# One front stage for a cross-attention kernel: Q and K planes kept on chip, all values projected ahead of the attention

**Profile.** The page is one execution under the profiler, slowest core; times in us unless marked ns, Lnnn a source line. Parts: engine busy times, 40 slices in busy tenths (PEclk is TensorE's granted clock), DMA queues, the critical chain, the costliest instruction groups (busy, mean ns, idle before and its releaser), DMA issues. The chain is left out here.

```text
span 982.9 us, 24957 instructions
## 1 busy us (share of the span) xinstructions
PE 653.1 (66%) x7907; PEld 557.7 (57%) x7908; DVE 613.0 (62%) x1733; ACT 514.0 (52%) x1011; POOL 341.1 (35%) x398
## 2 busy tenths in 40 slices
PE   1261599999976451038699599706777724599977
PEld 1130588898965341037699599704565611277766
DVE  1292366777768741018588388615665839889987
ACT  1182466676752131017588488603445309888864
POOL 6351244444446177759300000067770700000000
PEclk9997699999985555559799799956878555599999
DMA  6489498999907252134122022122220011000002
GB/s 64 95 279 166 113 107 99 104 112 108 108 6 213 73 159 74 51 101 141 55 67 67 24 66 66 30 69 65 67 63 0 1 33 59 0 1 0 0 22 64
DMA packets 104326, 73.54 MB, mean 75 GB/s; under 512 B 17712, under 2 KB 97728, under 8 KB 104128
## 3 DMA queue, kind: packets, MB, share of 16 engines
q1 hardware_dynamic: 97184, 59.20, 32.0%
q0 software_dynamic: 6064, 13.19, 5.1%
q10 hardware_dynamic: 1008, 0.26, 0.1%
HBM read 45.10 MB, written 24.99 MB: 71 GB/s over the span
## 5 line engine op out<-in xcount | busy, mean ns | idle before, releaser
L1299 POOL DMA_INDIRECT attend_rows<-ys_dram,build_slot x64 | 64.1, 1001 | 185.2 <-POOLq L115 166.7
L1207 ACT ACTIVATE experts_gated<-experts_g_ps,build_gb 102x256 f32<-102x256 f32 x156 | 64.7, 466 | 103.0 <-PE experts_g_ps L1179 103.0
L582 POOL TENSOR_TENSOR attend_split<-attend_probs,attend_split 128x512 bf16<-128x512 f32 x64 | 72.9, 1159 | 97.9 <-ACT attend_probs L720 97.9
L1240 DVE SCALAR_TENSOR_TENSOR experts_z<-experts_u_ps,build_ub,experts_gated 102x256 f32<-102x256 f32 x156 | 68.0, 478 | 20.3 <-issue 10.2
L952 POOL DMA_INDIRECT xs_dram<-build_XHL,build_slot x64 | 61.5, 960 | 37.2 <-issue 19.2
L1179 PE MATMUL experts_g_ps<-experts_xt,part_WG 128*102 128x256 bf16 x468 | 68.2, 285 | 1.5 <-issue 1.3
L1166 PE MATMUL experts_xt_ps<-build_identB,experts_xs 128*128 128x128 bf16 x156 | 16.1, 230 | 77.3 <-issue 77.3
L1191 PE MATMUL experts_y_ps<-part_WD,experts_hh 102*128 x936 | 62.6, 224 | 6.9 <-issue 3.9
L1179 PE MATMUL experts_u_ps<-experts_xt,part_WU 128*102 128x256 bf16 x468 | 66.6, 280 | 0.0
L1226 DVE COPY experts_xt<-experts_xt_ps 128x512 bf16<-128x512 bf16 x39 | 16.2, 415 | 76.9 <-PE experts_xt_ps L1166 76.9
L1191 PEld LDWEIGHTS experts_y_ps<-part_WD,experts_hh 102*128 102x128 bf16 x936 | 58.0, 100 | 9.4 <-issue 8.1
(11 more groups left out here) (291 smaller groups left out, 1826.5 us busy)
## 6 DMA issues: line engine op xcount, KB each, us to landing
part_K<-k_dram SPq DMA_DIRECT2D x96, 128.0 KB, 5.6
part_Q<-q_dram SPq DMA_DIRECT2D x96, 64.0 KB, 5.0
xs_dram<-route_zeros SPq DMA_DIRECT2D x13, 384.0 KB, 5.1
experts_xs<-xs_dram SPq DMA_DIRECT2D x39, 128.0 KB, 2.4
ys_dram<-experts_ys SPq DMA_DIRECT2D x39, 128.0 KB, 1.9
q_dram<-project_q_split SPq DMA_DIRECT2D x8, 512.0 KB, 2.9
k_dram<-project_k_split SPq DMA_DIRECT2D x8, 512.0 KB, 4.0
experts_w<-in_L_ffn_w_dram POOLq DMA_DIRECT2D x16, 256.0 KB, 3.4
```

What stands on the lines that cost most here:

```text
L582: pool.tensor_tensor(by_half(split[w][:, 1, :], bank), by_bank(probs[:, bank, :]), by_half(split[w][:, 0, :], bank), ALU.subtract).then_in ...
L1207: last = act.activation(gated[j][:, c * ST:(c + 1) * ST], g_ps[j][0:R0, c * ST:(c + 1) * ST], ACT.Identity, bias=one(T.gb[:, ds(e, 1), j * ...
L1240: last = dve.scalar_tensor_tensor(z[j][:, c * ST:(c + 1) * ST], u_ps[j][0:R0, c * ST:(c + 1) * ST], one(T.ub[:, ds(e, 1), j * HC + c:j * H ...
L1299: pool.indirect_dma_start(rows[g % 2][:, t, k, :], None, T.ys_dram[:, :], bass.IndirectOffsetOnAxis(ap=T.slot[:, k, g * G + t:g * G + t + ...
```

**Old kernel.**

| | us |
|---|---|
| median of 3 runs (lowest, highest) | 986.95 (984.33, 986.98) |
| profiled execution: its own time | 984.66 |
| profiled execution: span of the trace | 982.9 |
| PE busy, matmul | 653.1 (66%) |
| VectorE busy | 613.0 (62%) |
| ScalarE busy | 514.0 (52%) |
| GpSimd busy | 341.1 (35%) |
| mean granted clock of TensorE | 0.804 of full speed |

**Computes.**

```python
def attn(q, k, v):                     # q = layernorm(x), k = v = ctx
    qh = heads(q @ Wq.T + bq); kh = heads(k @ Wk.T + bk); vh = heads(v @ Wv.T + bv)
    scores = einsum('bhid,bhjd->bhij', qh, kh)
    t = einsum('bhid,rd->bhir', qh, w_rel)
    bias = take_along_axis(t, i + j)   # row r = i + j of w_rel
    p = softmax((scores + bias) / sqrt(8))
    return concat(einsum('bhij,bhjd->bhid', p, vh)) @ Wo.T + bo
x = x + attn(layernorm(x), ctx, ctx)
x = x + ffn0(layernorm(x)); x = x + attn1(ctx, ctx, layernorm(x)); x = x + ffn1(layernorm(x))
```

**Modification.** The three stages become one stage, `front`, without barriers inside. Q and K planes stay on chip (`q_planes`, `k_planes`), and the attention's operands are loaded from there, into three buffers in place of two. K planes are stored without their zeros: the zeros are set once in the buffers, and 12 loads a group fill only the owned rows, in runs of 64 elements, beside 6 loads of Q. The values of all batches are projected and split group by group, right after the context's transposes, into `V_all` (36 KB a partition). `Wrel` is made by two VectorE operations instead of 12 DMAs. Context and `x` are loaded ahead of the relative weights; the second layer's weights, small biases and constants are prepared in the middle or at the end of the projection. The addition of the output bias moves into the attention, pair by pair. Scratch tiles share space with the attention's buffers.

```diff
+BUFS = 3
...
-    for par in range(2):
-        for s in range(3):
-            row = par * 48 + s * 16
-            sp.dma_start(T.Q[v][row:row + 16, :, :],
-                         T.q_dram[2 * TERM_HIGH[s] + par, :, ds(g * AT, AT)]
-                         .rearrange("(hp r) t -> r hp t", r=16)).then_inc(T.planes_in[v], 16)
-            sp.dma_start(T.K[v][row:row + 16, :, :],
-                         T.k_dram[TERM_W[s], :, ds(g * 2 * AT, 2 * AT)]
-                         .rearrange("(hp r) t -> r hp t", r=16)).then_inc(T.planes_in[v], 16)
-def project0(nc, I, T):
+    for s in range(3):
+        for par in range(2):
+            row = s * 32 + par * 16
+            sp.dma_start(T.Q[v][row:row + 16, :, :], T.q_planes[:, 2 * TERM_HIGH[s] + par, ds(g * AT, AT)])\
+                .then_inc(T.planes_in[v], 16)
+            for h2 in range(2):
+                sp.dma_start(T.K[v][row + h2 * DK:row + (h2 + 1) * DK, :, :, h2, :],
+                             T.k_planes[h2 * 64:h2 * 64 + 64, TERM_W[s], ds(g, 1), :]).then_inc(T.planes_in[v], 16)
+LOADS = 6 + 12
...
-def project0(nc, I, T):
...
+def front(nc, I, T):
...
+        Wrel = a.sb("Wrel", [QROWS, SEQ // 2, 2, SEQ], BF16)
+        wrel_rows = a.sb("wrel_rows", [QROWS, P], BF16)
+        wrel_in = a.sb("wrel_in", [P, 2, DK])
+        wrel_rep = a.sb("wrel_rep", [P, 3, 2, 2, DK])
+        sel = a.sb("sel", [48, HP, 2, SEQ], BF16)
+        T.Q = Q = [a.sb(f"Q{v}", [QROWS, HP, AT], BF16) for v in range(BUFS)]
+        T.K = K = [a.sb(f"K{v}", [QROWS, HP, 2 * AG, 2, SEQ], BF16) for v in range(BUFS)]
+        T.q_planes = q_planes = a.sb("q_planes", [P, 4, NT], BF16)
+        T.k_planes = k_planes = a.sb("k_planes", [P, 2, AGROUPS, AT], BF16)
+        V_all = a.sb("V_all", [P, 2, HP, BATCH, 2, DK + 1], BF16)
+        halves = a.sb("halves", [P, 2])
...
+        def value(g, part, h2):
+            return V_all[:, part, :, 2 * G * g:2 * G * (g + 1), h2, 0:DK]
+        def made(h2):
+            return banks[:, :, :].rearrange("p k (b hp h d) -> p hp (k b) h d", hp=HP, h=2, d=DK)[:, :, :, h2, :]
...
-                        sp.dma_start(T.q_dram[:, :, ds(g * GT, GT)].rearrange("n p t -> p n t"), q_split[w][:, :, :])\
-                            .then_inc(planes_out[w], 16)
...
+                def group(g):
+                    at_least(sp, ct_done, g - 1)
+                    sp.dma_start(cx[g % 2], c_d[:, g * G:(g + 1) * G, :]).then_inc(c_in[g], 16)
+                    sp.dma_start(T.X[:, g * G:(g + 1) * G, :], x_d[:, g * G:(g + 1) * G, :]).then_inc(x_in[g], 16)
+                group(0)
+                for par in range(2):
+                    sp.dma_start(wrel_in[:, par, :], I["L0_xattn_w_rel"][par:par + P, :]).then_inc(rel_in, 16)
...
+                group(4)
+                group(5)
+                sp.wait_ge(k_zero, 1)
+                sp.wait_ge(q_low, 2)
+                sp.wait_ge(k_low, 1)
+                load_planes(sp, T, 0, 0)
+                group(6)
+                group(7)
+                sp.wait_ge(k_zero, 2)
+                load_planes(sp, T, 1, 1)
+                sp.wait_ge(k_zero, 3)
+                sp.wait_ge(q_low, 4)
+                sp.wait_ge(k_low, 2)
+                load_planes(sp, T, 2, 2)
+                sp.dma_start(T.gb0[:, :], I["L0_ffn_gate_b"].partition_broadcast(P)).then_inc(T.bias_in, 16)
+                sp.dma_start(T.db0[:, :, :], I["L0_ffn_down_b"].partition_broadcast(P)).then_inc(T.bias_in, 16)
+                sp.wait_ge(q_low, 2 * GROUPS)
+                sp.wait_ge(k_low, GROUPS)
+                def load(g, v):
+                    sp.wait_ge(st_ready, 2 * AG * (g - BUFS + 1))
+                    load_planes(sp, T, g, v)
+                load(BUFS, 0)
+                with sp.Fori(0, (AGROUPS - BUFS - 1) // BUFS) as it:
+                    for n in range(BUFS + 1, 2 * BUFS + 1):
+                        load(it * BUFS + n, n % BUFS)
...
+                def double(g):
+                    pool.wait_ge(ct_copied, g + 1)
+                    at_least(pool, v_done, g)
+                    pool.tensor_copy(twice, T.ctxT[:, g * GT:(g + 1) * GT].rearrange("p (b j) -> p b j", j=SEQ).unsqueeze(2)
+                                     .to_broadcast([P, 2 * G, 2, SEQ])).then_inc(doubled, 1)
+                ln.root(pool, 0, 0)
+                pool.memset(q_planes[:, :, 0:NT // 4].bitcast(F32), 0.0).then_inc(q_zero, 1)
+                pool.wait_ge(q_zero, 1)
+                pool.memset(V_all[64:P, 1, :, :, 0, 0:DK].rearrange("p hp b d -> p (hp b) d"), 0.0).then_inc(v_set, 1)
+                pool.wait_ge(v_set, 2)
...
+                        x = flat2(T.X[:, ds(p - 2, 1), :])
+                        pool.tensor_tensor(x, x, T.bo0[:, :], ALU.add).then_inc(biased, 1)
...
+                        pe.wait_ge(doubled, g + 1)
+                        for b in range(2 * G):
+                            last = pe.matmul(banks[:, b // 4, b % 4 * P:(b % 4 + 1) * P],
+                                             twice[:, b, :, :].rearrange("p h j -> p (h j)"), T.WT[:, 2, :],
+                                             start=True, stop=True)
+                        last.then_inc(v_done, 1)
...
-                def values(p, u):
-                    pe.wait_ge(cg_ready, p + 1)
-                    at_least(pe, v_ready, 2 * p)
-                    for b in range(2):
-                        last = pe.matmul(v_ps[:, b * P:(b + 1) * P],
-                                         cg[u % 2][:, b, :, :], T.WT[:, 2, :], start=True, stop=True)
-                    last.then_inc(v_done, 1)
...
-                    if live(p):
-                        values(p, u)
...
+                        act.activation(k_planes[:, 0, 2 * g:2 * g + 2, :], k_ps[:, :].rearrange("p (a t) -> p a t", a=2),
+                                       ACT.Identity, bias=T.bcol[:, 1:2]).then_inc(k_high, 1)
...
+                        for h2 in range(2):
+                            act.activation(value(g, 0, h2), made(h2), ACT.Identity, scale=halves[:, h2:h2 + 1]).then_inc(v_high, 1)
...
-                        act.wait_ge(v_done, q + 1)
-                        at_least(act, pv_done, q - 1)
-                        for h2 in range(2):
-                            act.copy(value(w, 0, h2), made(h2)).then_inc(v_high, 1)
...
+                            dve.tensor_tensor(value(g, 1, h2)[rows], made(h2)[rows], value(g, 0, h2)[rows], ALU.subtract)\
+                                .then_inc(v_low, 1)
...
+                        for h2 in range(2):
+                            dve.tensor_scalar(Wrel[:, :, h2, :], windows(wrel_rows[:, :]), T.owns[0:QROWS, h2:h2 + 1], None,
+                                              ALU.mult).then_inc(rel_ready, 1)
...
-                        dve.wait_ge(v_high, 2 * q + 2)
-                        at_least(dve, pv_done, q - 1)
-                        for h2 in range(2):
-                            dve.tensor_tensor(value(w, 1, h2), made(h2), value(w, 0, h2), ALU.subtract).then_inc(v_ready, 1)
...
-STAGES = ((prepare, project0, attend0),
+STAGES = ((front,),
```

More of the change, by code:

```diff
@@ L120, in windows @@
     return bass.AP(tensor=row.tensor, offset=row.offset, ap=[row.ap[0], (2, SEQ // 2), (1, SEQ)])
[L123 to L168, removed]
-                for par in range(2):
-                    for s in range(3):
-                        for h2 in range(2):
[L172 to L246, removed]
-                    if kind in ("small", "gates"):
-                        continue
-                    dve.wait_ge(high_done, n + 1)
-                    out, src = result(kind, ring[n % 4], e, 1)
-                    high, _ = result(kind, ring[n % 4], e, 0)
-                    dve.tensor_tensor(out, src, high, ALU.subtract).then_inc(low_done, 1)
-                dve.wait_ge(iotas, 3)
-                dve.tensor_scalar(T.row_i[:, :], T.row_i[:, :], DK, None, ALU.bitwise_and).then_inc(owned, 1)
-                dve.wait_ge(owned, 2)
-                dve.tensor_scalar(T.owns[:, 0:1], T.row_i[:, 0:1], 0.0, None, ALU.is_equal)
-                dve.tensor_scalar(T.owns[:, 1:2], T.row_i[:, 1:2], 0.0, None, ALU.is_gt)
-                dve.tensor_copy(T.iotaB[:, :], T.iota_i[:, :])
-                dve.tensor_copy(T.iotaP[:, :], T.iota_p[:, :])
-                for n, bo in enumerate((T.bo0, T.bo1)):
-                    dve.wait_ge(fold_turned, n + 1)
-                    dve.tensor_copy(bv_t[:, n, :], fold[n][:, 0:P]).then_inc(fold_copied, 1)
-                    dve.wait_ge(folded, n + 1)
-                    dve.tensor_tensor(bo[:, :], bo[:, :], fold[n][:, P:2 * P], ALU.add)
@@ L347, in project0, with steps @@
         x_d = I["x"].rearrange("b s d -> (b s) d").rearrange("(n p) d -> p n d", p=P)
         c_d = I["ctx_1024"].rearrange("b s d -> (b s) d").rearrange("(n p) d -> p n d", p=P)
+        BEFORE = 3 * SEQ // 8
+        PAIRS, PEELED = BUFS * AG, 8
+        LATE = GROUPS + 2
+        def steps(eng, step):
+            for p in range(PEELED):
```

(188 more changed lines are left out.)

434 lines of the change are left out of this document (215 added, 219 removed).

**Effect.** Run time went up by 1.4%.

| | before | after |
|---|---|---|
| median of four runs, us | 986.97 | 1001.11 |
| ratio (95% interval) | | 1.0137 (1.0093 to 1.018) |
| span of the trace, us | 982.9 | 1000.7 |
| first score transpose of the attention, us | 111.29 | 77.32 |
| last score transpose, us | 284.33 | 299.18 |

The kernel is 1.4% slower. The part ahead of the attention became 34.0 us shorter, the attention 48.8 us longer, the rest 3.0 us longer: together the 17.8 us by which the span grew. The wait of 28.3 us for the attention's first matmul and the Wrel copies are gone.

What follows compares the result with a forecast made beforehand. Before the attention it took transfers, not an engine, as the bound; inside, PE was nearly full. Terms: -20.6 - 28.3 + 22 - 4 = -31 us, giving 956 us, range 925 to 1080.

Steps and rivals of the forecast that it cites:

- Ahead of the attention: Front of the kernel: Wrel copies gone -20.6 us, wait for the attention's first matmul gone -28.3, value matmuls moved in +22.
- In the attention: Attention's 32 pairs: removing the value matmuls brings the maxima's subtraction about 0.13 us earlier a pair, -4 us in all.
- The reasoning that VectorE's shift, not PE, would then set the pair: Attention pair: the maxima's subtraction waits for VectorE's shift, so removing 0.68 us of value matmuls gains only about 0.13 us.
- The way to end slower that the forecast named: Attention's K loads: at 1.72 us each, 20.6 us a group against 10.8 of work, kernel near 1075 us; slower 0.38.
- The break-even that the forecast put near 15 us a group: Attention's K loads: queue time a group, near 15 us, at which the change would neither gain nor lose.

**Why the prediction was wrong.**

The forecast was 956 us and faster; measured were 1001.11 us, 1.4% slower than 986.97 us. The time lay inside the range of 925 to 1080, but that is no merit of the mechanism: the range was wide because of the K loads, and another cause made the kernel slower. The direction was wrong.

**The main cause: the weighing matmuls' operand address came from a register.** The values of all batches lie in one tile, and in the loop PE must find those of its pair by the loop's counter. The 24 matmuls that weigh the values of a pair take 0.77 us with fixed addresses and about 2.05 us so, and the transposes behind them run at half the clock. The attention took 221.9 us from its first to its last score transpose, against 173.0 before. With a fixed value address alone (the values of six fixed pairs are read) the changed kernel took 983.02 us in place of 1001.11; with the attention's steps unrolled, so that all addresses are fixed, 973.19 us, 1.1% faster than the kernel before. The old kernel with nothing but the large tile and its register address took 1040.64 us; of the 55 us more, 42.5 lie in the attention, and 11.2 ahead of it, where the larger tile is cleared. So the sign of the result is this cost. The forecast had no term for it: it saw the matmuls of the values go and didn't look at the addresses of those that stay, though the weighing's line changes in the diff:

```diff
-                                             V[w][:, vh, hp, :, :, :].rearrange("p b h d -> p (b h d)"),
+                                             V_all[:, vh, hp, ds(2 * p, 2), :, :].rearrange("p b h d -> p (b h d)"),
```

The trace shows where the time goes: a matmul with a register operation ahead of it, which computes its address, starts 117 ns after the one before, and one that takes an address from a register without such an operation starts after 37 ns. The Trainium skill, TensorE: Matmul & The Clock Gate, section "Wait — 56ns, not 53.3ns?", says that with hardware decode off the sequencer's own program spends about 62 ns on a matmul, and that this is the bound where a matmul has less array work. This trace doesn't show such a bound: the 37 ns lie below it, and the 117 ns go with the register operations.

**Ahead of the attention (forecast: 20.6 us of Wrel copies and 28.3 us of waiting go, 22 us of value matmuls come): right in sign, 7 us short.** That is -27 us; the first score transpose came 34.0 us earlier (111.29 to 77.32 us). The value matmuls cost PE 18.1 us there, and how much of it was hidden isn't shown. The delay by the plane loads was not foreseen; with half of the K loads left out of the unrolled kernel the first transpose came 7.9 us earlier still.

**In the attention (forecast: -4 us): this is the step that failed.** It came out at +48.8 us. By the busy time of PE's groups: weighing +30.3 us (55.3 against 25.0), transposes +21.9, the other matmuls that slowed with the clock about +14, value matmuls -22.3, the rest waits. Taken away one after the other, the register addresses were worth 26.4 us (221.9 to 195.5 unrolled) and half of the K loads 19.5 us (to 176.0). The reasoning that VectorE's shift, not PE, would then set the pair was sound as far as it went: where the weighing was quick and the planes in time, pairs at the full clock took 5.2 us, 0.2 less than before, where the forecast had 0.13. But the clock dipped in every second or third pair, so that a pair took 5.5 us on average, as before. Even without the address cost this part of the change was worth nothing.

**The clock had no term.** The forecast read PE as nearly full before the change and priced every matmul at that pace. The granted clock in the loop fell from 1.00 to 0.66. Neither part did that alone: the slow weighing with the value matmuls kept left it at 0.90, the quick weighing without them at 0.87. In the loop of the changed kernel it fell at the end of a slow weighing or right behind it, and returned behind score matmuls; why the two together cost so much more is open.

**The way to end slower that the forecast named (K loads at 1.72 us each, as the Wrel copies, 20.6 us a group): the loads were near a limit, but the price was too high, and they are not what showed.** A K load held the queue 0.66 us, a group's 18 loads of Q and K about 13 us. That is longer than two pairs at the old pace (10.9 us), so it became the limit as soon as the weighing was quick: PE waited for planes 12.6 us unrolled and 19.9 us with the fixed address alone. With half of the K loads left out (the scores of every second head then lack their keys) the unrolled kernel took 946.09 us in place of 973.19. In the kernel as changed two pairs took about 15 us, and PE waited for no plane. The break-even that the forecast put near 15 us a group was right in size: with the fixed address alone the loads took 14.4 us a group and the kernel 983.02 us, against 985.19 us for the kernel before on the same chip. The Trainium skill, DMA: Bandwidth & Descriptors, section "Why small descriptors are slow (HBM only)", says that copies from SBUF to SBUF don't suffer from small pieces. The queue's rows agree only in part: a K load of 32 KB in pieces of 128 bytes took 0.66 us, a Q load of 64 KB 0.60 us.

What stays open: why some loads of Q took twice as long with the fixed address alone, the clock, and 3.0 us behind the attention.

**What to carry to other kernels.**

Moving work out of a loop often turns a fixed operand address into one that is computed from the loop's register; look for that in the diff and price it on every instruction that reads the operand, first of all on small matmuls in a row. Compare the time of a whole run of matmuls, not the mean of one. When a limit is taken away, work out the next one too: here a slow weighing covered a transfer limit of 13 us a group.

**What the runs showed of the hardware that was not expected.**

- The same 24 matmuls (128x128 weights, 36 columns) take 0.77 us with fixed addresses and 1.8 to 2.2 us where 16 register operations compute the moving operand's address, at the upper clock level too (2.06 us at 1.00). Of these matmuls, those without such an operation ahead start 37 ns after the one before, the others 117 ns.
- A copy within the chip of 32 KB to 8 partitions in pieces of 128 bytes held the SyncE queue 0.66 us when it read 64 partitions; the Wrel copies of the same size and destination form, reading 8 partitions, held it 1.72 us. Small loads of biases ran beside the Wrel copies, and which of the differences counts was not tried.
- In the changed kernel the clock stood at its lower level half a microsecond after each of the 24 slow weighings of 1.9 to 2.2 us, though PE counted as busy all the time. With the value matmuls kept, in the old kernel, this was so after 5 of 28.
